# Band factors and band products of a graph attention layer, split by row blocks across the second adjacency sweep

## The chip, the cores and the metric

The program runs on one core of one Trainium2 chip. The metric is the device time in microseconds of a whole execution; a kernel's time is the median of its executions.

## The reference, cut to what matters

The input is a node matrix x of 3327 x 128 and a dense, non-negative weighted adjacency of 3327 x 3327 with few entries. A graph layer and a feed-forward layer with attention and experts follow each other. The change lies in the graph layer's attention, three heads of this form (h is the normalised x; adj without its diagonal is both node_adj and edge_adj):

```python
hW = h @ W
hp = (node_adj > 0) @ hW
hm = (node_adj < 0) @ hW
e_plus = leaky_relu(concatenate([hp, hm], axis=1) @ a, 0.2)[:, 0]
e_minus = leaky_relu(concatenate([hm, hp], axis=1) @ a, 0.2)[:, 0]
att = where(edge_adj > 0, e_plus[None, :], NEG_INF)
att = where(edge_adj < 0, e_minus[None, :], att)
att = softmax(att, axis=1)
head = att * edge_adj @ hW
```

Besides, node_support = adj @ h feeds two GRU cells. So per node and head there is one value e, and row i of the softmax needs the sum of exp(e_j) over the neighbours j of i.

## The kernel before, in words

The nodes are padded to 3328, 26 blocks of 128. The transposed adjacency is read in two sweeps of 26 tiles each (`SWEEPS`: output blocks 0 to 13, then 14 to 25); a tile is 128 rows by 1792 or 1536 columns in fp32, and a ring of four tile slots (`at`) is filled by SP's queue, which waits for `s_free`, the count of finished tiles.

`spmm_program` does the sweeps. For each tile VectorE takes out the diagonal where it crosses it (`clean`, L254) and makes two 0/1 masks, positive into `MASK`, which is kept, and negative into `mm` (`masks`, L260 and L263); `s_mask` counts them. TensorE multiplies the tile itself with H into `ps`, four or three pieces of 512 columns (`support`, L313), and the masks with U3 into `pe_e` (`edges`, L324), support first in odd tiles, edges first in even ones. At a sweep's end ScalarE copies `ps` to NS (L306) and VectorE copies `pe_e` to E (L294); TensorE begins the next sweep after both (`s_out`).

`edge_program` turns E into one column per block: 26 products with a selection matrix (L388), then leaky relu, the value's sign flip, and `ep`, the values by block and head (L399 to L403). It also finds out whether any value falls outside the bands' span or any adjacency entry is negative (L397, L404 to L411); the flag `signed` decides the branch behind it.

`bands_program` makes the sums of exponentials without a common shift: the span of e is cut into 12 bands, and each value has a factor in the one band that it falls into. VectorE and ScalarE make the factors of all 26 blocks and split each into three bf16 parts U (L454 to L463, Exp at L517); TensorE multiplies MASK with U, 26 x 26 products of 128 x 108 (L542); `s_sum` says when rows 0 to 15 and rows 16 to 25 are summed (`HALVES`). For each of these halves VectorE finds the logarithm of the sum (`shifts`, L488 to L508), and its result is spread over the partitions by 26 diagonal products (L473, L550). `merged_program` then goes through the adjacency a third time.

Instructions of one engine run in the order of the program; between engines only the semaphores order them. `step` chains VectorE's instructions by a semaphore.

Of the kernel before, what the change touches and what calls it, by code (L numbers as in the profile page):

```python
# [5 lines left out]
P = 128  # L6
# [4 lines left out]
HEADS = 3  # L11
# [14 lines left out]
HALVES = [(0, 16), (16, 10)]  # L26
AHEAD = 2
# [34 lines left out]
def pieces(cols, size=BANK):  # L62

    return [(a, min(size, cols - a)) for a in range(0, cols, size)]
# [146 lines left out]

def spmm_program(nc, t, T, MASK):
# [6 lines left out]
    with ExitStack() as ctx:  # L219
# [4 lines left out]
        ps = ctx.enter_context(nc.psum_tensor("a_ps", [P, 4 * BANK], F32))  # L224
        pe_e = ctx.enter_context(nc.psum_tensor("a_pe", [P, 4 * BANK], F32))
        s_tile = T["s_tile"]
        s_free, s_fix, s_mask, s_sum, s_out, s_dve = map(sem, ("free", "fix", "mask", "sum", "out", "dve"))
        s_tr, s_ht, s_u, s_uc, s_U, s_U3 = map(sem, ("tr", "ht", "u", "uc", "U", "U3"))
        block = ctx.enter_context(nc.Block())
        sweeps = [(i, first, nb, tiles(first, nb, i * NB)) for i, (first, nb) in enumerate(SWEEPS)]  # L230
        UBANK = 3 * BANK

# [14 lines left out]
        def _(v):  # L247
# [39 lines left out]
            for i, first, nb, todo in sweeps:  # L287
                for b in todo:
                    if b.n >= RING:
                        clean(b, first)  # L290
                        masks(b, first, nb)
                v.wait_ge(s_sum, i + 1)
                for k, (a, w) in enumerate(pieces(nb * P)):
                    m = v.tensor_copy(E[0:EP, first * P + a:first * P + a + w],  # L294
                                      pe_e[EP * (k % 2):EP * (k % 2) + EP, a:a + w])
                m.then_inc(s_out, 1)
            v.wait_ge(s_out, 2 * len(SWEEPS))

        @block.scalar
        def _(a):  # L300
            for k, (b0, nb) in enumerate(QCH):
                a.wait_ge(s_tr, k + 1)
                a.copy(HTR[:, b0 * P:(b0 + nb) * P], pe_e[:, (k % 3) * BANK:(k % 3) * BANK + nb * P]).then_inc(s_ht, 1)
            for i, first, nb, todo in sweeps:
                a.wait_ge(s_sum, i + 1)
                a.copy(NS[:, first * P:(first + nb) * P], ps[:, 0:nb * P]).then_inc(s_out, 1)  # L306
            a.wait_ge(s_out, 2 * len(SWEEPS))

        @block.tensor
        def _(pe):  # L310
            def support(b, nb):
                for a, w in pieces(nb * P):
# [44 lines left out]
            for i, first, nb, todo in sweeps:  # L357
                if i:
                    pe.wait_ge(s_out, 2 * i)
                for b in todo:  # L360
                    if b.n >= RING:
                        pe.wait_ge(s_mask, b.n + 1)
                        if b.n % 2:
                            support(b, nb)
                            edges(b, first, nb).then_inc(s_free, 1)
                        else:
                            edges(b, first, nb)
                            support(b, nb).then_inc(s_free, 1)
                pe.wait_ge(s_free, (i + 1) * NB)
                pe.sem_inc(s_sum, 1)  # L370


def edge_program(nc, t, T):


    E, Ecol, EcolN, ep = T["E"], T["Ecol"], T["EcolN"], T["ep"]
    with ExitStack() as ctx:
        sem = lambda name: ctx.enter_context(nc.semaphore("l_" + name))
        neg, out = (ctx.enter_context(nc.sbuf_tensor("l_" + n, [P, 1], F32)) for n in ("neg", "out"))
        low, high = (ctx.enter_context(nc.sbuf_tensor("l_" + n, [P, NB * HEADS], F32)) for n in ("low", "high"))  # L380
        ps = ctx.enter_context(nc.psum_tensor("l_ps", [P, 2, BANK], F32))
        s_col, s_dve, s_out, s_count = map(sem, ("col", "dve", "out", "count"))
        block = ctx.enter_context(nc.Block())

        @block.tensor
        def _(pe):
            for b in range(NB):
                m = pe.matmul(ps[:, 0, b * EROWS:(b + 1) * EROWS], E[0:EP, b * P:(b + 1) * P],  # L388
                              T["selE"][:], start=True, stop=True)
            m.then_inc(s_col, 1)  # L390
            pe.wait_ge(s_out, 1)
            pe.matmul(ps[0:1, 1, 0:1], out[:], T["ones"][:, 0:1], start=True, stop=True).then_inc(s_count, 1)

        @block.vector
        def _(v):
            step = chain(v, s_dve)
            v.tensor_reduce(neg[0:1, :], E[EW:EW + 1, :], AX, ALU.max)  # L397
            v.wait_ge(s_col, 1)
            step(v.tensor_copy(Ecol[:], ps[:, 0, 0:NB * EROWS]))  # L399
            step(v.scalar_tensor_tensor(Ecol[:], Ecol[:], ALPHA, Ecol[:], ALU.mult, ALU.max))  # L400
            v.tensor_scalar(EcolN[:], Ecol[:], -1.0, None, ALU.mult)
            plus = Ecol[:].rearrange("p (b e) -> p b e", e=EROWS)[:, :, 0:HEADS]
            step(v.tensor_copy(ep.rearrange("p (b h) -> p b h", h=HEADS), plus))  # L403
            v.tensor_scalar(low[:], ep, LOW, None, ALU.is_lt)  # L404
            step(v.tensor_scalar(high[:], ep, HIGH, None, ALU.is_ge))
            step(v.tensor_tensor(low[:], low[:], high[:], ALU.max))
            step(v.tensor_reduce(out[:], low[:], AX, ALU.max))
            v.sem_inc(s_out, 1)
            v.wait_ge(s_count, 1)
            step(v.tensor_tensor(neg[0:1, :], neg[0:1, :], ps[0:1, 1, 0:1], ALU.max))  # L410
            step(v.tensor_scalar(T["signed"][0:1, :], neg[0:1, :], 0.0, None, ALU.is_gt))  # L411


def bands_program(nc, t, T, MASK, ahead):
# [4 lines left out]
    NE3 = NB * HEADS  # L419
    U = room[:, 0:NB * PARTS * BCOLS // 2].bitcast(BF16).rearrange("p (b k c) -> p b k c", k=PARTS, c=BCOLS)  # L420
    at = [NB * PARTS * BCOLS // 2]
# [5 lines left out]
    value = part(NE3 * BANDS)  # L427
    held = SB[:, 0:HALVES[0][1] * BCOLS]
    L, NL, top, total = (T[k] for k in ("L", "NL", "top", "total"))
    with ExitStack() as ctx:  # L430
        sem = lambda name: T["sem"]("s_" + name)
        dg = ctx.enter_context(nc.sbuf_tensor("b_dg", [P, 2, HEADS, P], F32))
        ps = ctx.enter_context(nc.psum_tensor("b_ps", [P, 8, BANK], F32))
# [4 lines left out]
        edge, mid = T["edges"][:, 0:BANDS + 1], T["edges"][:, BANDS + 1:2 * BANDS + 1]  # L438
# [11 lines left out]
        def _(v):  # L450
            step = chain(v, s_dve)
            ge = SB[:, NE3 * BANDS:NE3 * (2 * BANDS + 1)].rearrange("p (n k) -> p n k", k=BANDS + 1)
            u, hot = cube(value, NE3), cube(SB, NE3)
            v.tensor_tensor(ge, ep.unsqueeze(2).to_broadcast([P, NE3, BANDS + 1]),  # L454
                            edge.unsqueeze(1).to_broadcast([P, NE3, BANDS + 1]), ALU.is_ge)
            step(v.tensor_tensor(u, bc3(ep, NE3), mid.unsqueeze(1).to_broadcast([P, NE3, BANDS]), ALU.subtract))
            v.tensor_scalar(value, value, 80.0, -80.0, ALU.min, ALU.max).then_inc(s_z, 1)
            step(v.tensor_tensor(hot, ge[:, :, 0:BANDS], ge[:, :, 1:BANDS + 1], ALU.subtract))
            v.wait_ge(s_exp, 1)
            step(v.tensor_tensor(u, u, hot, ALU.mult))  # L460
            flat = value.rearrange("p (b c) -> p b c", c=BCOLS)
            for k in range(PARTS):
                m = v.tensor_copy(U[:, :, k, :], flat)  # L463
                if k < PARTS - 1:
                    step(m)
                    step(v.tensor_tensor(flat, flat, U[:, :, k, :], ALU.subtract))
            m.then_inc(s_u, 1)
# [47 lines left out]
        def _(a):  # L515
            a.wait_ge(s_z, 1)
            a.activation(value, value, ACT.Exp).then_inc(s_exp, 1)  # L517
# [18 lines left out]
        def _(pe):  # L536
            pe.wait_ge(s_u, 1)
            for g, (first, nb) in enumerate(HALVES):
                for i in range(first, first + nb):
                    c = (i % 4) * PARTS * BCOLS  # L540
                    for j in range(NB):
                        m = pe.matmul(ps[:, i // 4, c:c + PARTS * BCOLS], MASK[:, j, i * P:(i + 1) * P],  # L542
                                      U[:, j].rearrange("p k c -> p (k c)"), start=(j == 0), stop=(j == NB - 1),
                                      skip_group_check=True)
                m.then_inc(s_sum, 1)
# [497 lines left out]
def positive_path(nc, t, T, room):  # L1043
# [3 lines left out]
    with nc.sbuf_tensor("NM", [P, HEADS, NP], F32) as NM:  # L1047
# [3 lines left out]
        bands_program(nc, t, T, room.bitcast(FP8).rearrange("p (b i) -> p b i", i=NP), slots[0:AHEAD])  # L1051
        merged_program(nc, t, T, slots, parts[2:6])
# [1066 lines left out]
def build(nc, t, out):  # L2119

    with ExitStack() as ctx:
# [7 lines left out]
        with ExitStack() as graph:  # L2129
# [19 lines left out]
            with ExitStack() as c1:  # L2149
                E = c1.enter_context(nc.sbuf_tensor("E", [P, NP], F32))  # L2150
                T["E"] = T["EST"] = E[:]
                with ExitStack() as c2:
# [8 lines left out]
                    with ExitStack() as c3:  # L2161
                        T["X"] = XR[:]
                        T["SQ"] = room[:, 0:NP].rearrange("p (b c) -> p b c", c=C)
                        norm_program(nc, t, T)
                    spmm_program(nc, t, T, room.bitcast(FP8).rearrange("p (b i) -> p b i", i=NP))
                    rest.close()
                    edge_program(nc, t, T)
# [4 lines left out]
                    with nc.If(signed < 1):  # L2172
                        positive_path(nc, t, T, room)
# [123 lines left out]
```

## Time and profile before

| | us |
|---|---|
| median of 3 runs | 1616.7 (1615.26 to 1622.78) |
| the profiled execution | 1617.27 |
| its span, first to last instruction | 1615.5 |
| TensorE busy (matmul) | 1432.0 |
| VectorE busy | 1073.3 |
| ScalarE busy | 664.4 |
| the two sweeps, about | 23 to 230 |
| edge columns and factors, about | 230 to 255 |
| band products and shifts, about | 255 to 319 |

In the rows below PE is TensorE's matmul, PEld its weight load, DVE VectorE, ACT ScalarE, SPq the transfer queue of SyncE. L12 is line 12 of the kernel. The granted clock (PEclk) is a share of 2.4 GHz; it takes the values 1.00 and 0.50, and a stretch with both shows a mean.

### The profile page before, as it was taken

To read this page: it belongs to the slowest core of one execution; us is meant where nothing else is said; L and a number is where in the kernel's file an instruction comes from. 1 tells how busy PE (TensorE), PEld (TensorE's weight loads), DVE (VectorE), ACT (ScalarE), POOL (GpSimd) and SP (SyncE) were. 2 spreads that over 40 slices of the span, in tenths; PEclk is the share of its full clock that TensorE was granted. 3 is DMA by queue.
4 is the path that set the end of the run, shared out by engine and by line. 5 is a ranking of instruction groups with operands and counts; after the bars stand their busy time and mean duration, and the time that the engine had idled before them with its cause. 6 is when DMAs were issued, how large, how long until landed. Compare 5 with 4: busy or idle time off the path is not lost. (4 is left out here: it accounts for less than half of the span.)

```text
span 1615.5 us, 23307 instructions
## 1 busy us (share of the span) xinstructions
PE 1432.0 (89%) x9630; PEld 713.1 (44%) x9630; DVE 1073.3 (66%) x1525; ACT 664.4 (41%) x599; POOL 100.9 (6%) x109
## 2 busy tenths in 40 slices
PE   4898996789999999999895787899989999889992
PEld 4343446334444444444343343333333333467772
DVE  5565643688888888888277868768686765035653
ACT  3000000487767767767255221333434444433330
POOL 0000000000000000000000000000000003500256
PEclk9899997989999999999897859999999999989996
DMA  4576730232232232220100235000000001111233
GB/s 162 186 257 198 251 118 2 109 149 85 85 127 84 85 125 87 85 85 0 45 0 27 100 75 178 2 2 1 2 2 2 2 1 59 44 53 53 71 87 101
DMA packets 58586, 128.67 MB, mean 80 GB/s; under 512 B 6853, under 2 KB 43757, under 8 KB 54765
## 3 DMA queue, kind: packets, MB, share of 16 engines
q1 hardware_dynamic: 55149, 120.31, 22.5%
q0 software_dynamic: 3328, 6.82, 1.4%
q8 instruction: 79, 1.29, 0.3%
q14 instruction: 30, 0.25, 0.0%
HBM read 109.52 MB, written 13.76 MB: 76 GB/s over the span
## 5 line engine op out<-in xcount | busy, mean ns | idle before, releaser
L650 PE MATMUL m_G<-room,m_hw 128*128 128x512 f32 (+1 forms) x1092 | 442.5, 565 | 6.5 <-DVE room L592 6.5
L650 PEld LDWEIGHTS m_G<-room,m_hw 128*128 128x128 f32 x1092 | 208.5, 191 | 242.5 <-issue 225.7
L1632 DVE TENSOR_REDUCE t_pm<-t_M 128x1 f32<-128x512 f32 (+3 forms) x392 | 232.9, 631 | 101.1 <-PE t_M L1472 64.5
L1589 ACT ACTIVATE t_pt<-t_S 128x2048 f32<-128x2048 f32 (+1 forms) x110 | 168.6, 1532 | 278.8 <-PE t_S L1525 181.1
L1472 PE MATMUL t_M<-KA,QA 96*32 96x512 bf16 (+3 forms) x1568 | 140.7, 382 | 28.3 <-DVE t_pm L1632 23.4
L313 PE MATMUL a_ps<-a_at,H 128*128 128x512 f32 (+1 forms) x364 | 158.1, 587 | 0.0
L592 DVE TENSOR_TENSOR room<-room 128x3328 f32<-128x3328 f32 x42 | 150.8, 3619 | 7.0 <-ACT room L620 4.4
L586 DVE TENSOR_SCALAR room<-NM,Ecol 128x3328 f32<-128x3328 f32 x52 | 101.6, 1953 | 65.9 <-PE m_G L650 64.1
L1472 PEld LDWEIGHTS t_M<-KA,QA 96*32 96x32 bf16 x1568 | 39.1, 96 | 168.1 <-DVE t_pm L1632 144.0
L1519 PE MATMUL t_S<-Q,K 32*128 32x512 f32 (+3 forms) x880 | 109.0, 565 | 3.8 <-ACT t_pt L1589 1.2
L622 ACT ACTIVATE room<-room 128x3328 f32<-128x3328 f32 x26 | 77.4, 2976 | 80.6 <-DVE room L586 80.6
L313 PEld LDWEIGHTS a_ps<-a_at,H 128*128 128x128 f32 x364 | 69.5, 197 | 83.9 <-issue 83.2
L1543 PE MATMUL t_O<-t_pt,V 128*32 128x512 f32 (+3 forms) x880 | 98.7, 524 | 0.6 <-ACT t_rec L1582 0.5
L1550 PE MATMUL t_D<-t_pt,ones 128*32 128x512 f32 (+3 forms) x880 | 97.5, 518 | 0.0
L625 ACT ACTIVATE room<-NM,EcolN 128x3328 f32<-128x3328 f32 x26 | 80.0, 3077 | 15.2 <-PE m_G L650 15.2
L620 ACT ACTIVATE room<-room 128x3328 f32<-128x3328 f32 x26 | 77.4, 2977 | 20.5 <-DVE room L586 20.5
L306 ACT COPY NS<-a_ps 128x1792 f32<-128x1792 f32 (+1 forms) x2 | 3.1, 1546 | 199.4 <-PEq L370 199.4
L1735 POOL DMA_INDIRECT xtable<-R,x_slot x52 | 50.1, 964 | 533.7 <-DVE x_slot L1829 518.4
L628 ACT ACTIVATE room<-room 128x3328 f32<-128x3328 f32 x26 | 77.4, 2978 | 0.8
L260 DVE TENSOR_SCALAR room<-a_at 128x1792 fp8e4<-128x1792 f32 (+1 forms) x52 | 53.4, 1026 | 36.0 <-DMA a_at<-in_adjT 35.1
L1938 DVE TENSOR_TENSOR e_hh<-e_sg,e_ps 128x341 f32<-128x341 f32 x66 | 33.7, 510 | 60.7 <-ACT e_sg L2005 51.4
L2005 ACT ACTIVATE e_sg<-e_ps 128x341 f32<-128x341 f32 x66 | 30.1, 457 | 90.0 <-PE e_ps L2075 90.0
(291 smaller groups left out, 1770.1 us busy)
## 6 DMA issues: line engine op xcount, KB each, us to landing
a_at<-in_adjT SPq DMA_DIRECT2D x26, 896.0 KB, 4.8
room<-in_adjT SPq DMA_DIRECT2D x14, 1664.0 KB, 6.7
a_at<-in_adjT SPq DMA_DIRECT2D x26, 768.0 KB, 4.3
XR<-in_adjT SPq DMA_DIRECT2D x6, 1664.0 KB, 7.0
H<-in_adjT SPq DMA_DIRECT2D x6, 1664.0 KB, 7.1
e_xt<-xtable SPq DMA_DIRECT2D x15, 256.0 KB, 3.1
ytable<-e_y SPq DMA_DIRECT2D x15, 256.0 KB, 2.4
q_cs<-in_rope SPq DMA_DIRECT2D x1, 3328.0 KB, 10.8
```

Source lines behind the costliest of these rows:

```text
L313: m = pe.matmul(ps[:, a:a + w], H[:, b.row, :], at[:, b.slot, a:a + w], start=b.start, stop=False, skip_group_check=True)
L586: v.tensor_scalar(ys[n % NY], NM[:, h, :], Ecol[:, b * EROWS + h:b * EROWS + h + 1], 0.0, ALU.add, ALU.min).then_inc(s_z, 1)
L592: v.tensor_tensor(ys[n % NY], ys[n % NY], slots[b % NA], ALU.mult).then_inc(s_w, 1)
L620: a.activation(ys[n % NY], ys[n % NY], ACT.Exp).then_inc(s_y, 1)
L625: a.activation(ys[(n + 2) % NY], NM[:, 2, :], ACT.Relu, scale=-1.0, bias=EcolN[:, b * EROWS + 2:b * EROWS + 3]).then_inc(s_relu, 1)
L650: m = pe.matmul(G[:, k, 0:w], hw[:, b % 2, h * C:(h + 1) * C], ys[n % NY][:, c0:c0 + w], start=(n == 0), stop=(n == HEADS * NB - 1), skip_ ...
L1472: m = pe.matmul(bank[r:r + HD, 0:w], QA[0:STACK, h, q + r:q + r + HD], KA[0:STACK, h // REP, kc * BANK:kc * BANK + w], start=True, stop=no ...
L1519: pe.matmul(S[:, h, col:w], K32[r, kb * P:(kb + 1) * P], Q32[r, q0 + col:q0 + w], start=True, stop=False, tile_position=(HD * h, 0))
L1543: pe.matmul(O[r, col:w], V[:, kb, g:g + HD], pt[:, n % 2, h, col:w], start=n == first[c], stop=False, skip_group_check=True, tile_position ...
L1550: m = pe.matmul(D[HD * h:HD * (h + 1), col:w], T["ones"][:, 0:HD], pt[:, n % 2, h, col:w], start=n == first[c], stop=False, skip_group_che ...
L1589: a.activation(pt[:, n % 2, :, col:w], S[:, :, col:w], ACT.Exp, scale=float(HD) ** -0.5).then_inc(s_e, 1)
L1632: v.tensor_reduce(pm[:, kc, h, s:s + 1], bank[:, 0:w], AX, ALU.max).then_inc(s_mr, 1)
```

## The change

The factors and products of row blocks 0 to 13 (`FIRST_ROWS`) are separated from those of blocks 14 to 25. The columns, the flag and the factors of the first 14 blocks are made inside sweep 1, VectorE's share in ten pieces behind the masks of ten tiles; the column products come after the sweep's fourth tile. Of the 26 x 14 products with these factors, 112 (rows 12 to 15 and 0 to 3) come at the end of `spmm_program`, around the column products of the other 12 blocks, and 252 at the beginning of `bands_program`, ahead of the wait for the other factors; the 26 x 12 products of the second factors follow. `edge_program` is gone, its work is in `spmm_program`. At the turn from sweep 0 to sweep 1 the first tile's masks are made ahead of the copies to E, ScalarE copies in pieces with a semaphore each, and TensorE's first tile begins with the support, piece by piece behind these copies. One PSUM tensor of 8 banks is held through both programs; the first factors lie in the free rows of XR.

```diff
+FIRST_ROWS = 14
+SOONER = [(12, 16), (0, 4)]
+LATER = [(4, 12), (16, 26)]
...
+def columns(v, step, T, j0, nb, src, wide, flag):
...
+    step(v.tensor_copy(x, src))
+    step(v.scalar_tensor_tensor(x, x, ALPHA, x, ALU.mult, ALU.max))
+    v.tensor_scalar(y, x, -1.0, None, ALU.mult)
...
+    step(v.tensor_copy(ep.rearrange("p (b h) -> p b h", h=HEADS), plus))
+    yield
+    v.tensor_scalar(low, ep, LOW, None, ALU.is_lt)
+    step(v.tensor_scalar(high, ep, HIGH, None, ALU.is_ge))
+    step(v.tensor_tensor(low, low, high, ALU.max))
+    step(v.tensor_reduce(flag, low, AX, ALU.max))
+    yield
...
+def band_factors(v, step, T, j0, nb, value, hot, ge, U, s_z, s_exp, s_u):
...
+    step(v.tensor_tensor(cube(value), ep.unsqueeze(2).to_broadcast([P, n, BANDS]),
+                         mid.unsqueeze(1).to_broadcast([P, n, BANDS]), ALU.subtract))
+    v.tensor_scalar(value, value, 80.0, -80.0, ALU.min, ALU.max).then_inc(s_z, 1)
+    yield
+    step(v.tensor_tensor(ge, ep.unsqueeze(2).to_broadcast([P, n, BANDS + 1]),
+                         edge.unsqueeze(1).to_broadcast([P, n, BANDS + 1]), ALU.is_ge))
+    yield
+    step(v.tensor_tensor(cube(hot), ge[:, :, 0:BANDS], ge[:, :, 1:BANDS + 1], ALU.subtract))
+    yield
+    v.wait_ge(s_exp, 1)
+    step(v.tensor_tensor(value, value, hot, ALU.mult))
+    yield
...
+    for k in range(PARTS):
+        m = v.tensor_copy(U[:, :, k, :], flat)
+        if k < PARTS - 1:
+            step(m)
+            step(v.tensor_tensor(flat, flat, U[:, :, k, :], ALU.subtract))
+            yield
+    m.then_inc(s_u, 1)
+    yield
...
+def band_products(pe, ps, MASK, U, rows, j0, j1):
...
+    for i in range(*rows):
+        c = (i % 4) * PARTS * BCOLS
+        for j in range(j0, j1):
+            m = pe.matmul(ps[:, i // 4, c:c + PARTS * BCOLS], MASK[:, j, i * P:(i + 1) * P],
+                          U[:, j - j0].rearrange("p k c -> p (k c)"), start=(j == 0 and i % 4 == 0),
+                          stop=(j == NB - 1), skip_group_check=True)
+    return m
... VectorE, sweep 1 of spmm_program
+            clean(todo[0], later)
+            masks(todo[0], later, some)
+            kept(0, first, nb)
+            early = first_columns()
+            for k, b in enumerate(todo[1:]):
+                clean(b, later)
+                masks(b, later, some)
+                if k >= 4:
+                    next(early, None)
+            kept(1, later, some)
+            v.tensor_reduce(neg[0:1, 1:2], E[EW:EW + 1, later * P:NP], AX, ALU.max)
+            v.wait_ge(s_col, 2)
...
+            for _ in columns(v, step, T, later, some, pe_e[:, UBANK:UBANK + some * EROWS], wide2, out[:, 1:2]):
+                pass
+            v.sem_inc(s_flag, 1)
... ScalarE
-                a.copy(NS[:, first * P:(first + nb) * P], ps[:, 0:nb * P]).then_inc(s_out, 1)
+                for at_, w in pieces(nb * P):
+                    a.copy(NS[:, first * P + at_:first * P + at_ + w], ps[:, at_:at_ + w]).then_inc(s_ns, 1)
+                if i == 0:
+                    a.wait_ge(s_z, 1)
+                    a.activation(value, value, ACT.Exp).then_inc(s_exp, 1)
... TensorE
+            pe.wait_ge(s_mask, b.n + 1)
+            support(b, nb, wait=True)
+            pe.wait_ge(s_out, total_out[0])
+            pe.wait_ge(s_ns, 4)
+            edges(b, first, nb).then_inc(s_free, 1)
+            for k, b in enumerate(todo[1:]):
+                tile(b, first, nb)
+                if k == 2:
+                    to_columns(ps[:, UBANK:UBANK + FIRST_ROWS * EROWS], 0, FIRST_ROWS)
+            pe.wait_ge(s_free, 2 * NB)
+            pe.sem_inc(s_sum, 1)
+            pe.wait_ge(s_factor, 1)
+            band_products(pe, both, MASK, U0, SOONER[0], 0, FIRST_ROWS)
+            pe.wait_ge(s_out, total_out[1])
+            to_columns(pe_e[:, UBANK:UBANK + nb * EROWS], first, nb)
+            pe.wait_ge(s_ns, 7)
+            band_products(pe, both, MASK, U0, SOONER[1], 0, FIRST_ROWS)
+            pe.wait_ge(s_flag, 1)
+            for k in range(2):
+                m = pe.matmul(pe_e[0:1, UBANK + COUNT:UBANK + COUNT + 1], out[:, k:k + 1], T["ones"][:, 0:1],
+                              start=k == 0, stop=k == 1)
+            m.then_inc(s_count, 1)
... TensorE, bands_program
+            for rows in LATER:
+                band_products(pe, ps, MASK, U0, rows, 0, FIRST_ROWS)
             pe.wait_ge(s_u, 1)
-            for g, (first, nb) in enumerate(HALVES):
+            for first, nb in HALVES:
+                m = band_products(pe, ps, MASK, U1, (first, first + nb), FIRST_ROWS, NB)
                 m.then_inc(s_sum, 1)
```

## Rows read from the trace of the kernel before

**Rows 1.** Stretches of the span: length, busy us per engine (instructions), PEclk, DMA share, GB/s

```profile
146.00:230.00 84.00, 83.42 (x308) 33.20 (x306) 47.98 (x61) 0.45 (x1) 0.00 (x0) 0.98 0.65 207
230.00:255.00 25.00, 9.52 (x59) 9.36 (x60) 16.58 (x24) 3.26 (x3) 0.00 (x0) 0.59 0.00 1
255.00:293.00 38.00, 34.35 (x674) 34.19 (x672) 12.02 (x24) 3.49 (x4) 0.00 (x0) 0.95 0.08 26
```

**Rows 2.** Timeline at the sweeps' turn: start us, length us, what [idle before <-releaser]

```profile
129.48 30.80 SPq L242 DMA_DIRECT2D a_at<-in_adjT  x8
...
139.80 0.27 PE L324 MATMUL a_pe<-a_mm,U 128*32 128x256 fp8e4 x1
140.33 1.65 ACT L306 COPY NS<-a_ps 128x1792 f32<-128x1792 f32 x1 [111.84 <-PEq L370]
140.33 2.53 DVE L294 COPY E<-a_pe 64x512 f32<-64x512 f32 x4 [7.84 <-PEq L370]
...
145.06 0.58 PE L324 MATMUL a_pe<-room,U 128*32 128x512 fp8e4 x1 [4.89 <-DVE a_mm L263]
...
146.03 7.04 PE L313 MATMUL a_ps<-a_at,H 128*128 128x512 f32 x12
...
153.97 5.42 PE L313 MATMUL a_ps<-a_at,H 128*128 128x512 f32 x12
```

**Rows 3.** Timeline from the last edge products to the shifts' second half

```profile
229.03 0.38 PE L324 MATMUL a_pe<-room,U 128*32 128x512 fp8e4 x1
...
229.55 2.08 DVE L294 COPY E<-a_pe 64x512 f32<-64x512 f32 x3 [6.85 <-PEq L370]
...
232.17 3.61 DVE L397 TENSOR_REDUCE l_neg<-E 1x1 f32<-1x3328 f32 x1 [0.53 <-PEq L219]
232.17 8.97 PE L388 MATMUL l_ps<-selE,E 64*128 64x6 f32 x52 [2.75 <-PEq L219]
241.17 0.32 DVE L399 COPY Ecol<-l_ps 128x156 f32<-128x156 f32 x1 [5.40 <-PE l_ps L388]
...
243.24 0.19 PE L392 MATMUL l_ps<-ones,l_out 128*1 128x1 f32 x2 [2.10 <-DVEq L408]
...
244.99 1.22 DVE L454 TENSOR_TENSOR XR<-rowed,edges 128x1014 f32<-128x1014 f32 x1 [1.21 <-PEq L377]
...
254.63 34.72 PE L542 MATMUL b_ps<-H,room 128*128 128x108 bf16 x676 [11.21 <-DVE H L463]
276.79 2.15 DVE L488 TENSOR_REDUCE XR<-b_ps 128x144 f32<-128x432 f32 x4 [22.21 <-PE b_ps L542]
...
286.66 0.19 DVE L508 TENSOR_SCALAR rowed<-rowed 128x48 f32<-128x48 f32 x1
...
289.46 1.41 DVE L488 TENSOR_REDUCE XR<-b_ps 128x144 f32<-128x432 f32 x3 [2.62 <-PE b_ps L542]
```

**Rows 4.** Stretches: column products alone (two rows), TensorE alone (three rows)

```profile
232.10:234.60 2.50, 2.43 (x22) 2.46 (x23) 1.00 0.00 0
235.00:241.00 6.00, 6.00 (x29) 6.00 (x29) 0.50 0.01 3
...
30.50:33.00 2.50, 2.50 (x25) 1.00 0.00 0
33.50:39.00 5.50, 5.50 (x27) 0.50 0.01 3
...
140.20:142.00 1.80, 0.00 (x0) 1.00 0.45 65
```

**Rows 5.** Groups of one form: ScalarE's 512-column copy, busy us, mean ns

```profile
L303 ACT COPY HT<-a_pe 128x512 f32<-128x512 f32 x6 | 3.3, 590 | 8.1 <-PE a_pe L338 8.1
```

**Rows 6.** Timeline near sweep 1's end: a mask, and edge products

```profile
219.28 0.95 DVE L263 TENSOR_SCALAR a_mm<-a_at 128x1536 fp8e4<-128x1536 f32 x1
...
222.49 0.39 PE L324 MATMUL a_pe<-room,U 128*32 128x512 fp8e4 x1
...
228.81 0.39 PE L324 MATMUL a_pe<-a_mm,U 128*32 128x512 fp8e4 x1
```

More of the change, by code:

```diff
@@ L223, in spmm_program @@
         uc, U, Ub = tile("uc", [P, 2, HEADS]), tile("U", [P, NB, EROWS]), tile("Ub", [P, NB, EROWS], BF16)
-        ps = ctx.enter_context(nc.psum_tensor("a_ps", [P, 4 * BANK], F32))
-        pe_e = ctx.enter_context(nc.psum_tensor("a_pe", [P, 4 * BANK], F32))
+        both = T["banks"]
+        ps, pe_e = (both[:, k:k + 4, :].rearrange("p k c -> p (k c)") for k in (0, 4))
+        neg, out = (ctx.enter_context(nc.sbuf_tensor("l_" + n, [P, 2], F32)) for n in ("neg", "out"))
         s_tile = T["s_tile"]
@@ L231, in spmm_program @@
         UBANK = 3 * BANK
+        x0 = T["XRows"]
+        n0 = FIRST_ROWS * HEADS
+        COUNT = 128
+        total_out = [4, 7]
+        value, hot, ge = x0[:, 0:n0 * BANDS], x0[:, n0 * BANDS:2 * n0 * BANDS], x0[:, 2 * n0 * BANDS:n0 * (3 * BANDS + 1)]
+        wide = [x0[:, n0 * (3 * BANDS + 1 + k):n0 * (3 * BANDS + 2 + k)] for k in range(2)]
+        U0 = first_factors(T)
         @block.sync
@@ L286, in _, with kept @@
                 masks(b, first, nb)
[L287 to L291, printed above, removed]
+            def kept(i, first, nb):
                 v.wait_ge(s_sum, i + 1)
                 for k, (a, w) in enumerate(pieces(nb * P)):
-                    m = v.tensor_copy(E[0:EP, first * P + a:first * P + a + w],
-                                      pe_e[EP * (k % 2):EP * (k % 2) + EP, a:a + w])
-                m.then_inc(s_out, 1)
@@ L297, in _, with first_columns @@
-            v.wait_ge(s_out, 2 * len(SWEEPS))
+                    v.tensor_copy(E[0:EP, first * P + a:first * P + a + w],
+                                  pe_e[EP * (k % 2):EP * (k % 2) + EP, a:a + w]).then_inc(s_out, 1)
+                v.wait_ge(s_out, total_out[i])
+            def first_columns():
+                v.wait_ge(s_col, 1)
+                yield from columns(v, step, T, 0, FIRST_ROWS, ps[:, UBANK:UBANK + FIRST_ROWS * EROWS], wide, out[:, 0:1])
+                step(v.tensor_reduce(neg[0:1, 0:1], E[EW:EW + 1, 0:FIRST_ROWS * P], AX, ALU.max))
+                yield
+                yield from band_factors(v, step, T, 0, FIRST_ROWS, value, hot, ge, U0, s_z, s_exp, s_factor)
@@ new lines, in _ @@
+            _, first, nb, todo = sweeps[0]
+            for b in todo[RING:]:
+                clean(b, first)
+                masks(b, first, nb)
+            _, later, some, todo = sweeps[1]
+            clean(todo[0], later)
[7 more added lines that the diff above has]
+                    next(early, None)
@@ L356, in _ @@
                 edges(b, first, nb).then_inc(s_free, 1)
[L357 to L370, printed above, removed]
@@ L373, in edge_program @@
[L373 to L411, printed above, removed]
@@ new lines, in tile, with to_columns @@
+            def tile(b, first, nb):
+                pe.wait_ge(s_mask, b.n + 1)
+                if b.n % 2:
+                    support(b, nb)
+                    edges(b, first, nb).then_inc(s_free, 1)
+                else:
+                    edges(b, first, nb)
+                    support(b, nb).then_inc(s_free, 1)
+            def to_columns(o, first, nb):
+                for b in range(nb):
+                    m = pe.matmul(o[:, b * EROWS:(b + 1) * EROWS], E[0:EP, (first + b) * P:(first + b + 1) * P],
+                                  T["selE"][:], start=True, stop=True)
+                m.then_inc(s_col, 1)
@@ new lines, in _ @@
+            for b in todo[RING:]:
+                tile(b, first, nb)
+            pe.wait_ge(s_free, NB)
+            pe.sem_inc(s_sum, 1)
+            _, first, nb, todo = sweeps[1]
+            b = todo[0]
+            pe.wait_ge(s_mask, b.n + 1)
+            support(b, nb, wait=True)
+            pe.wait_ge(s_out, total_out[0])
+            pe.wait_ge(s_ns, 4)
+            edges(b, first, nb).then_inc(s_free, 1)
+            for k, b in enumerate(todo[1:]):
+                tile(b, first, nb)
+                if k == 2:
+                    to_columns(ps[:, UBANK:UBANK + FIRST_ROWS * EROWS], 0, FIRST_ROWS)
@@ L426, in bands_program @@
     work = part(HALVES[0][1] * BCOLS)
-    value = part(NE3 * BANDS)
+    value = part(HALVES[0][1] * BCOLS)
+    late = NR1 * HEADS
     held = SB[:, 0:HALVES[0][1] * BCOLS]
@@ L437, in bands_program @@
         bc3 = lambda x, n: x.unsqueeze(2).to_broadcast([P, n, BANDS])
-        edge, mid = T["edges"][:, 0:BANDS + 1], T["edges"][:, BANDS + 1:2 * BANDS + 1]
+        mid = T["edges"][:, BANDS + 1:2 * BANDS + 1]
         cube = lambda x, n: x[:, 0:n * BANDS].rearrange("p (n k) -> p n k", k=BANDS)
@@ L451, in _ @@
             step = chain(v, s_dve)
[L452 to L467, printed above, removed]
+            hot, ge = SB[:, 0:late * BANDS], SB[:, late * BANDS:late * (2 * BANDS + 1)]
+            for _ in band_factors(v, step, T, FIRST_ROWS, NR1, value[:, 0:late * BANDS], hot, ge, U1, s_z, s_exp, s_u):
+                pass
             def diagonals(blocks):
@@ L516, in _ @@
             a.wait_ge(s_z, 1)
-            a.activation(value, value, ACT.Exp).then_inc(s_exp, 1)
+            a.activation(value[:, 0:late * BANDS], value[:, 0:late * BANDS], ACT.Exp).then_inc(s_exp, 1)
             def spread_out(blocks):
@@ L1040, in settle, with positive_path @@
         engine.nop()
-def positive_path(nc, t, T, room):
+def positive_path(nc, t, T, room, held):
     settle(nc)
```

49 lines of the change are left out of this document (34 added, 15 removed).

## The prediction

> **What bounds the kernel now.** I read the busy time by stage first [rows 1]. In the second sweep (146 to 230 us) TensorE is busy 83.42 of 84 us: the array sets the pace, and VectorE, at 47.98 us, has 36 us to spare. From 230 to 255 TensorE is busy for only 9.52 of 25 us. From 255 to 293 it is busy again, 34.35 of 38 us, with the band products. So the loss that a reordering can get at is the 25 us between sweep and products, and a smaller hole between the sweeps.
>
> The timeline of that hole comes second [rows 2]. The last edge product of sweep 0 ends at 139.80 + 0.27 = 140.07. ScalarE and VectorE start copying the sums out at 140.33; VectorE ends at 142.86, and only then masks the first tile of sweep 1. TensorE restarts at 145.06, and slowly: its next twelve support instructions take 7.04 us where the twelve from 153.97 take 5.42.
>
> The timeline of the long gap comes third [rows 3]. Call the end of the last edge product T = 229.03 + 0.38 = 229.41. E is copied until 231.63, the block ends, 52 array instructions make the edge columns (232.17 to 241.14), VectorE works on them from 241.17, one count goes through TensorE at 243.24, VectorE begins the factors at 244.99, and the first band product stands at 254.63. The first 416 products let VectorE start at 276.79, the other 260 at 289.46; in between VectorE finishes the first half at 286.66 + 0.19 = 286.85 and waits 2.62 us. Nothing behind the row at 289.46 is edited, so the change is worth what that row moves.
>
> **Unit prices.** 260 products between 276.79 and 289.46 are 48.7 ns each. The first 416 should then take 20.26 us but took 276.79 - 254.63 = 22.16: a start at the lower clock costs 1.9 us [rows 3]. A column product is two array instructions; 22 to 23 of them ran in 2.5 us at granted clock 1.00 (0.114 us each) and 29 in 6.0 us at 0.50 (0.207 us) [rows 4].
>
> **Part 1, the hole between the sweeps.** The mask of tile 26 moves ahead of the copies. It costs 145.06 - 142.86 = 2.2 us of VectorE, inside the 7.84 us that it stood idle before its copies [rows 2]; its transfer is issued at 129.48, and what is queued behind it are those copies. TensorE now begins with the tile's support instead of its edges, and waits only for ScalarE's first copied piece: 0.59 us [rows 5], so 140.33 + 0.59 + about 0.1 = 141.0. Six instructions at 5.42/12 = 0.45 us end at 143.7 (later pieces come every 0.59 us and are used up every 0.90). The edges need all copies (142.86) and take half of 153.97 - 146.03 - 7.04 = 0.90 us: 144.15. Tile 27's mask stands behind the E copies: 142.86 + 2.2 = 145.1, a wait of 1 us. Its support ends at 147.8, the edges of 27 and 28 at 148.7, where the trace of before has 153.97. Gain 5.3 us, of which 2.0 us is clock: (7.04 - 5.42) plus half the edges again. Bounds: 3.3 if the clock falls in these waits of 0.9 and 1.0 us, 5.3 if not. I take 5.3, since the granted clock was still 1.00 until 142.0, 1.9 us into the old gap [rows 4].
>
> **Part 2, inside the second sweep.** TensorE gets 14 blocks of column products after tile 29, all on its path: 28 x 0.114 = 3.2 us. At the lower clock throughout, 28 x 0.207 = 5.8, plus 2.0 for the restart of the tiles behind: 7.8. I take 3.2. The old long run of such products, begun at 30.5, was still at 1.00 until 33.0 and at 0.50 from 33.5 [rows 4]; the stretch behind T, idling and column products, kept 1.00 until 234.6, 5.2 us on [rows 3, 4]. A run of 3.2 lies between them, nearer the first, so a fall behind it (2.0) belongs to my own case's range, and I leave it out of the value because of the dense tiles on both sides.
>
> VectorE gets the first columns, half the maximum and the first factors in ten pieces, one behind each tile's masks. By share of blocks (14 of 26): columns (243.24 - 241.17 = 2.1) x 0.54 = 1.1 (at most 2.1, if the fixed cost is all), maximum 3.61 x 0.54 = 1.9, factors (254.63 - 244.99 = 9.64) x 0.54 = 5.2 (at most 9.6) [rows 3]. That is 8.2 us, at most 13.6, over ten tiles, against 36 us idle [rows 1]. A tile's masks are ready at 219.28 + 0.95 = 220.23 and first used at 222.49 or later [rows 6]: 2.3 us in hand, and no piece is larger than 1.9. Of the added waits, the one for the columns stands ahead of the masks of tile 32 on; TensorE, which keeps VectorE waiting there, has tiles 30 and 31 to do first, 2 x 3.2 us, against a piece of about 1 us and masks of 2.2. So I cost this at nothing. ScalarE's Exp and its wait stand ahead of the copies of sweep 1, which come 60 us later: nothing. SP's loads are released by finished tiles as before, none is added or moved. The common PSUM tensor and the other start flags add no instruction: nothing.
>
> So T comes 5.3 - 3.2 = 2.1 us earlier (bounds: 4.5 later to 2.1 earlier).
>
> **Part 3, from T on.** TensorE starts 56 products at T + 0.1: 2.73 us, to 2.8. The E copies end at T + 2.2, so the wait for them is covered. 24 column instructions: 2.74 us (4.97 at the lower clock), to 5.6. The next 56 products: to 8.3; VectorE's columns behind them take 2.1 at most and are ready at 7.7, covered. From count to next program 244.99 - 243.24 = 1.75, plus 0.1 for two more instructions: T + 10.15, where before it was T + 15.58. There 252 products need only the early factors and start at once; the other factors (9.64 x 12/26 = 4.5 us, at most 9.6) lie beside their 12.3 us. After 252 + 192 = 444 products, 21.6 us, the first 16 rows are summed: T + 31.8, before T + 47.38. What is late next is VectorE: the last 120 products need 5.8 us, its first half 286.85 - 276.79 = 10.06. So its second half starts at T + 31.9 + 10.06 = T + 41.95, before T + 60.05: 18.1 us. Cover gone, the late factors cost 4.5 more.
>
> From this I take one slow restart of the products, 1.9 us: tiny products, 2.7 us of dense ones and 1.85 us of idling follow each other here, and in the old trace the clock fell between 5.2 and 5.6 us after T, over idling and tiny products [rows 3, 4].
>
> **A rule of the skill.** The 27 instructions from 33.5 to 39.0 fill that window wholly, and the granted clock in it is 0.50 (1.2 GHz), while it was 1.00 (2.4 GHz) up to 33.0 [rows 4]. The Trainium skill ("TensorE: Matmul & The Clock Gate", section "What's actually happening") says the clock follows how busy TensorE has recently been, activity lifting the throttle. By that rule, with busy as the profile lists it, both runs of column products would keep the full clock, as in rival B; the trace does not agree.
>
> **Sum.** 2.1 + 18.1 - 1.9 = 18.3 us. The profiled execution took 1617.27 us in all (span 1615.5), so 1599.0; the median of the runs, 1616.7, is 0.6 us lower, which I leave inside the rounding.
>
> **Rivals.**
> B, the clock holds everywhere: 20.2 us gained, 1597.1. For it: the two runs of column products are short, 3.2 and 2.7 us. Against: the old long run lost its clock after 2.5 to 3.0 us.
> C, the clock falls at each place: 2.0 at the hole, 2.6 + 2.0 in the sweep, 2.2 at the second columns, and the 1.9 already counted: 18.3 - 8.8 = 9.5, 1607.8. Against it: each gap is shorter than the ones in which a fall stands.
> D, the change does not do what it says: the early products do not start with the new program (TensorE is held at the branch or for instructions), so the second factors are waited for after all: 4.5 us, 1603.5. For it: the trace shows no TensorE restart behind this branch that was not waiting on data.
> E, slower than before: VectorE's ten pieces make the masks late, TensorE idles in the sweep and does the tiles at the lower clock. Two tiles take 228.81 - 222.49 = 6.32 us [rows 6], so one takes 3.16, and about as much again at the lower clock; it decides from six such tiles on (6 x 3.16 = 19), and with all 22 after tile 29 it is 70 - 18 us slower, 1668. At eight it is 1617.3 - 18.3 + 25 = 1624. Against it: 2.3 us in hand per tile, and a slowed TensorE gives VectorE time to catch up.
>
> **How the numbers follow.** My case 0.52 (1597 to 1602, with the one fall in the sweep or without), B 0.18, C and its halves 0.17 (1602 to 1609), D 0.07, E 0.03, and 0.03 for what I don't see. The range 1595 to 1607 takes in B with 2 us more and most of C; it leaves E, the end of C and the unseen out. Half a per cent of 1616.7 is 8.1 us, about what can be told from no change. Faster by more (below 1608.6): all but part of C, E and the unseen, 0.91. Within: 0.06. Slower: 0.03.
>
> **What would show it.** Right: TensorE restarts about 1 us after sweep 0 ends, on ScalarE's copy; in sweep 1 no TensorE idling on masks after tile 28, and one run of 28 tiny instructions of 3 to 4 us; from the last edge product to the first row reduction 32 to 34 us instead of 47.4; VectorE's two halves back to back, without the wait of 2.62; the program behind it as long as before. Wrong: waits of TensorE for masks, a stretch at 0.50 behind the column products of the sweep, the first band product of the new program waiting for the second factors, or a second VectorE half that still waits for products.

## The result, and the profile after

The changed kernel takes 1598.69 us in the median of 4 runs (1595.53 to 1599.98), the kernel before 1615.98 (1614.02 to 1622.78): a ratio of 0.9883, 95% interval 0.985 to 0.9916. The forecast was 1599.0. In the profiled executions the spans are 1615.5 and 1598.0 us. Where the 17.5 us between them lie, by the starts of rows that answer each other: 0.5 ahead of sweep 0's end, 0.1 in the second sweep, 17.7 from the last edge product to the second half of the shifts, 0.3 from there to the next program, and 1.1 given back in the 1297 us behind it.

The timeline of the changed kernel from the sweeps' turn on (start us, length us, engine, line; the rows that answer [rows 2]):

```profile
139.87 1.84 ACT L413 COPY NS<-a_ps 128x512 f32<-128x512 f32 x4 [110.70 <-PEq L486]
139.87 2.58 DVE L368 COPY E<-a_ps 64x512 f32<-64x512 f32 x4 [3.27 <-PEq L486]
...
140.59 2.81 PE L424 MATMUL a_ps<-a_at,H 128*128 128x512 f32 x6 [0.88 <-ACT NS L413]
...
144.69 2.84 PE L424 MATMUL a_ps<-a_at,H 128*128 128x512 f32 x6 [0.74 <-DVE a_mm L341]
...
148.43 5.42 PE L424 MATMUL a_ps<-a_at,H 128*128 128x512 f32 x12
...
154.32 3.29 PE L479 MATMUL a_ps<-selE,E 64*128 64x6 f32 x28
...
158.32 6.82 PE L424 MATMUL a_ps<-a_at,H 128*128 128x512 f32 x12
```

TensorE restarts 0.72 us after ScalarE's copies begin, where it was 4.73 us, and waits once more, 0.74 us, for tile 27's mask. The granted clock holds through both waits (length, TensorE busy, PEclk, DMA share, GB/s):

```profile
139.00:154.00 15.00, 13.38 (x55) 1.00 0.65 208
```

The pair of support runs that began 153.97 - 140.33 = 13.64 us after the copies now begins at 148.43 - 139.87 = 8.56: 5.1 us gained. The column products (L479) take 3.29 us. But the twelve support instructions behind them take 6.82 us instead of 5.42. The granted clock says why (same columns):

```profile
156.00:157.00 1.00, 1.00 (x11) 1.00 0.83 332
157.00:158.00 1.00, 1.00 (x12) 0.88 0.85 356
158.00:161.00 3.00, 3.00 (x5) 0.50 0.03 5
161.00:162.00 1.00, 1.00 (x4) 0.91 0.00 0
162.00:165.00 3.00, 3.00 (x8) 1.00 0.50 127
```

TensorE is busy through all of it, and the clock is at 0.50 from shortly before 158 to shortly after 161.

From the last edge product on (the rows that answer [rows 3]):

```profile
228.47 0.38 PE L435 MATMUL a_ps<-a_mm,U 128*32 128x512 fp8e4 x1
...
229.01 2.87 PE L268 MATMUL a_ps<-XR,room 128*128 128x108 bf16 x56 [0.15 <-PE a_ps L435]
...
231.81 2.84 PE L479 MATMUL a_ps<-selE,E 64*128 64x6 f32 x24
...
234.58 2.88 PE L268 MATMUL a_ps<-XR,room 128*128 128x108 bf16 x56
...
237.40 0.24 PE L508 MATMUL a_ps<-ones,l_out 128*1 128x1 f32 x4
...
239.28 0.61 DVE L240 TENSOR_TENSOR H<-rowed,edges 128x432 f32<-128x432 f32 x1 [1.22 <-PEq L287]
...
239.34 12.37 PE L268 MATMUL a_ps<-XR,room 128*128 128x108 bf16 x252 [1.70 <-PEq L287]
...
244.31 0.39 DVE L254 CAST H<-H 128x432 bf16<-128x432 f32 x1
...
261.05 2.15 DVE L576 TENSOR_REDUCE XR<-a_ps 128x144 f32<-128x432 f32 x4 [16.35 <-PE a_ps L268]
...
271.15 1.41 DVE L576 TENSOR_REDUCE XR<-a_ps 128x144 f32<-128x432 f32 x3
```

T is 228.85. Early products, column products and early products follow each other without a hole; 1.7 us pass at the end of the program and the branch; then 252 products run at once, at 12.37/252 = 49 ns each, while the second factors are finished at 244.70. The first half is reduced at T + 32.2, the second at T + 42.3, with no wait ahead of it in the bracket: VectorE comes straight from its first half.

### The profile page after: what moved, and what is told of

Its sections match the earlier page's. It is cut to its first block and busy times, and to the rows that moved or that the text cites. A ratio compares the mean times of both kernels' runs of the same rounds, so it can differ in the third digit from the quotient of the medians.

```text
span 1598.0 us, 23335 instructions
## 1 busy us (share of the span) xinstructions
PE 1427.6 (89%) x9632; PEld 707.2 (44%) x9632; DVE 1075.9 (67%) x1545; ACT 665.0 (42%) x605; POOL 101.0 (6%) x109
## 3 DMA queue, kind: packets, MB, share of 16 engines
q0 software_dynamic: 3328, 6.82, 1.4%
## 5 line engine op out<-in xcount | busy, mean ns | idle before, releaser
L710 ACT ACTIVATE room<-NM,EcolN 128x3328 f32<-128x3328 f32 x26 | 80.0, 3077 | 15.2 <-PE m_G L735 15.2
L413 ACT COPY NS<-a_ps 128x512 f32<-128x512 f32 (+1 forms) x7 | 3.4, 566 | 168.8 <-PEq L486 110.7
```

Source lines behind the costliest of these rows:

```text
L710: a.activation(ys[(n + 2) % NY], NM[:, 2, :], ACT.Relu, scale=-1.0, bias=EcolN[:, b * EROWS + 2:b * EROWS + 3]).then_inc(s_relu, 1)
```

## The experiments

The stages of every profiled execution, worked out from the starts of the same rows: A from ScalarE's copies at the end of sweep 0 to the last edge product; B and C from there to the first and the second row reduction; "low" the places in A to C where the granted clock stood at 0.50 while TensorE worked. The ratio is to the kernel before on the same chip.

| run | median us | ratio, 95% | A | B | C | low |
|---|---|---|---|---|---|---|
| before | 1615.98 | | 89.1 | 47.4 | 60.0 | turn; columns and first products |
| changed | 1598.7 | 0.9883 (0.985 to 0.9916) | 89.0 | 32.2 | 42.3 | columns in the sweep |
| e1 | 1612.9 | 0.9977 (0.9963 to 0.9991) | 84.0 | 49.0 | 61.7 | columns (earlier) and first products |
| e2 | 1605.7 | 0.992 (0.9889 to 0.9952) | 95.5 | 35.0 | 45.1 | turn; sweep, 6.8 us; end |
| e3 | 1601.4 | 0.99 (0.9869 to 0.9932) | 88.8 | 35.3 | 45.4 | end, twice |
| e4 | 1601.9 | 0.9902 (0.9864 to 0.9939) | 89.0 | 37.5 | 47.6 | sweep; end |
| e5 | 1594.0 | 0.9873 (0.9851 to 0.9896) | 89.0 | 25.4 | 38.1 | sweep |
| e7 | 1604.7 | 0.9948 (0.9921 to 0.9974) | 89.0 | 38.8 | 48.9 | sweep; first products |
| e8 | 1601.3 | 0.9909 (0.9881 to 0.9936) | 92.9 | 32.2 | 42.3 | none |
| e9 (changed) | 1598.9 | 0.9903 (0.988 to 0.9927) | 89.0 | 34.9 | 45.0 | sweep; end |
| e10 | 1594.1 | 0.9862 (0.9844 to 0.9881) | 87.5 | 28.6 | 41.3 | end, twice |
| e11 | 1594.0 | 0.9866 (0.9847 to 0.9884) | 87.5 | 27.0 | 38.3 | none |
| e12 (e5) | 1594.3 | 0.9866 (0.9846 to 0.9885) | 89.0 | 27.0 | 39.7 | sweep; end |

**e1, the turn alone**, put into the kernel before: the masks of the first tile ahead of the copies to E, and

```diff
+                    a.copy(NS[:, first * P + at_:first * P + at_ + w], ps[:, at_:at_ + w]).then_inc(s_ns, 1)
...
+                        if i and at_ == 0:
+                            support(b, nb, wait=True)
+                            pe.wait_ge(s_out, total_out[0])
+                            pe.wait_ge(s_ns, 4)
+                            edges(b, first, nb).then_inc(s_free, 1)
```

> The kernel before, with the turn between the sweeps alone changed (mask of the first tile ahead of the copies, ScalarE's copies in four pieces, first tile's support behind them piece by piece). Theory: TensorE restarts 0.7 to 0.9 us after sweep 0 ends, at granted clock 1.00, and the fourth pair of support runs begins about 5.1 us earlier than before; nothing eats this later, so the whole execution is 5 us shorter, 1611. Rival (the second sweep is paced by its loads, so an earlier start only makes TensorE wait in it): the sweep ends where it ended, 0 to 1 us gained.

A falls from 89.1 to 84.0: the 5.1 us are there and nothing in the sweep eats them. Yet 1.7 us of them are lost again behind T, where B grows from 47.4 to 49.0. The whole execution is 3.7 us shorter by the ratio (1616.19 x 0.0023), and not 5. The granted clock of e1:

```profile
228.00:229.00 1.00, 1.00 (x10) 0.78 0.00 0
229.00:230.00 1.00, 1.00 (x6) 0.50 0.00 0
```

It has fallen by 229, 4 us after this T (224.98), where before it held for 5.2 us; so more of the 52 array instructions of the column products ran at the lower clock.

**e2, the old turn** in the changed kernel: copies first, then the first tile's masks, and `tile(b, first, nb)` in place of the new beginning.

> The changed kernel with the old turn (copies first, then the first tile's masks, edges first); ScalarE's copies stay in pieces. Theory: 5.1 us longer than the changed kernel, about 1604, the sweep's own clock fall behind the column products unchanged. Rival (the turn's gain was eaten in the sweep): as the changed kernel, 1599.

A is 6.5 us longer. The turn makes 4.9 us of it: the pair of support runs begins 152.60 - 139.18 = 13.42 us after the copies, where the changed kernel has 8.56. The rest goes with a longer low stretch behind the column products, 6.8 us where the changed kernel's first profile has about 3.4; the expectation had this fall unchanged. C is 2.7 us longer too, with the clock low at the end, and the median is 7 us above the changed kernel's. The rival of both e1 and e2 is out: the turn's gain is not lost in a sweep paced by its loads.

**e3, the column products spread** over seven tiles:

```diff
-                if k == 2:
-                    to_columns(ps[:, UBANK:UBANK + FIRST_ROWS * EROWS], 0, FIRST_ROWS)
+                if 2 <= k < 9:
+                    to_columns(ps[:, UBANK + 2 * (k - 2) * EROWS:UBANK + 2 * (k - 1) * EROWS],
+                               2 * (k - 2), 2, k == 8)
```

> The changed kernel with the 14 blocks of column products of the second sweep in seven pairs of blocks, one pair behind each of seven tiles, instead of in one run; VectorE's ten pieces begin six tiles later. Theory (the run of 3.3 us of tiny products is what lowered the clock): granted clock 1.00 through the whole second sweep, its end 2.0 us earlier than in the changed kernel, time about 1597. Rival (the clock falls for the waits at the turn before it, or wherever that stretch lies): a stretch at 0.50 stays, and the time is 1599.

The clock came as forecast, the time did not (stretches of e3, TensorE alone):

```profile
139.00:154.00 15.00, 13.38 (x53) 1.00 0.66 207
154.00:184.00 30.00, 30.00 (x126) 1.00 0.66 210
184.00:229.60 45.60, 45.60 (x177) 1.00 0.63 205
236.00:238.00 2.00, 2.00 (x26) 0.50 0.00 0
243.00:245.00 2.00, 2.00 (x26) 0.50 0.00 0
```

The clock holds at 1.00 through the sweep, behind the same two waits at the turn; so in this profile the waits alone did not lower it. With e10 and e11 below there are three profiles with the run split and no fall in the sweep, against seven falls in eight with the run in one piece; so the fall hangs on the unbroken run, though it does not come in every execution. But A gains 0.2 us instead of 2.0, because each further interruption of the tiles costs time. The sweeps of e3 and e10 both keep the clock at 1.00, with seven interruptions and two: A is 88.79 and 87.54 us, so five more cost 1.25 us, 0.25 each. And this execution lost the clock twice at the end. As a version, e3 is no better than the changed kernel.

**e4, none early**: `SOONER` empty, `LATER = [(0, 16), (16, 26)]`.

> The changed kernel without the 112 products at the end of the sweep program; they stand at the head of the next one. The number of products is the same. Theory (they fill the waits for the copies of E and for VectorE's columns, and hold the clock up): the first half's row reduction comes 3.6 us later after the last edge product if the clock holds, 5.5 to 8 us if it falls over the tiny products and the gap: 1603 to 1606. Rival (only their number counts, not their place): no change, 1599.

B and C are 5.3 us longer than in the changed kernel's profile, with the clock low at the end. TensorE's waits say what the early products fill (who waited for whom: us in total, times, longest):

```profile
PE a_ps L479 <- DVE E L368: 2.4, 1, 2.4
PE a_ps L506 <- DVEq L399: 1.8, 1, 1.8
```

The waits are 2.4 us for the copies of E and 1.8 for VectorE's columns. The remaining 1.1 us goes with the low clock, which is an inference from the stretches and not measured by itself. The place of the 112 products counts, not their number alone. The median of e4's two runs, 1601.9, lies 3.2 us above the changed kernel's and below the 1603 to 1606 forecast; in the profile the programs behind, which no run edits, took about 4 us less than in the changed kernel's.

**e7, the products held**: `pe.wait_ge(s_u, 1)` ahead of the 252 products.

> The changed kernel with the wait for the second factors ahead of all products behind the branch, so that nothing hides these factors. Theory (the 252 early products hide all of them): the first half's row reduction comes 5.4 us later after the last edge product (239.3 to 244.7 in the changed kernel is the factors' length), 1.9 more if the clock falls in the longer gap: time 1604 to 1606. Rival (the gain came from elsewhere, the product order is of no weight): no change, 1599.

The first of them in e7's timeline:

```profile
244.25 13.59 PE L268 MATMUL a_ps<-XR,room 128*128 128x108 bf16 x252 [7.11 <-DVE H L254]
```

TensorE waits 7.11 us for the second factors, 5.4 more than the 1.7 at the branch, and starts at the lower clock: 13.59 us for what took 12.37. B is 6.6 us longer, and the median is 5.8 us above that of e9 on the same chip. So the factors' hiding is worth 5.4 us and 1.2 of clock.

**e8, more on VectorE**: `v.tensor_tensor(x0[:, 1700:2560], h0, h0, ALU.add)` behind the masks of each of 21 tiles.

> The changed kernel with an addition of 128x860 of no use on VectorE behind the masks of each of the 21 last tiles of the second sweep, about 1.1 us each, 23 us in all. Theory (VectorE has that time to spare in the sweep, and each mask is 2 to 3 us ahead of its use): no wait of TensorE for masks, the sweep as long as in the changed kernel within 0.5 us, time 1599. Rival (the ten pieces already use up what VectorE has in hand, so that TensorE waits as soon as more is put there): TensorE waits for masks, up to 1.1 us per tile and the lower clock behind it, 5 to 25 us longer.

This expectation missed: TensorE does wait for masks, as the rival said, but the median is only 2.4 us above that of e9 on the same chip, where the rival gave 5 to 25. TensorE's waits for masks in e8 (us in total, times, longest):

```profile
PE a_ps L426 <- DVE a_mm L341: 2.7, 4, 0.8
PE a_ps L437 <- DVE a_mm L341: 2.0, 4, 0.7
```

The stretch of the ten pieces in e8 (length, then busy us and instructions of PE, PEld, DVE, ACT, POOL, then PEclk) has VectorE full:

```profile
164.00:200.00 36.00, 32.03 (x119) 11.69 (x119) 35.14 (x45) 0.62 (x1) 0.00 (x0) 1.00 0.67 212
```

The same stretch of the changed kernel, and what is left of its sweep:

```profile
164.00:200.00 36.00, 36.00 (x141) 14.29 (x140) 27.02 (x37) 0.63 (x1) 0.00 (x0) 1.00 0.78 250
200.00:229.00 29.00, 28.85 (x110) 11.24 (x109) 13.75 (x17) 0.01 (x1) 0.00 (x0) 1.00 0.54 175
```

The same stretch of the kernel before:

```profile
164.00:200.00 36.00, 36.00 (x140) 14.18 (x140) 22.19 (x28) 0.00 (x0) 0.00 (x0) 1.00 0.79 249
```

In the changed kernel VectorE is busy 27.0 of the 36 us from 164 to 200, and only 13.8 of 29 behind them. In the kernel before it had 13.8 us idle in this stretch; the other 22 of the 36 us that the prediction took as spare lie outside it, where few of the pieces stand. A is 3.9 us longer than in the changed kernel, though this execution kept the clock at 1.00 all through A, with the one run of 28 in it; against e10, which kept it too, A is 5.3 us longer.

**e9, the changed kernel again**, unedited.

> The changed kernel once more, unedited. Theory A (which of the low stretches, the column products in the sweep, those at its end or the gap at the branch, loses the clock is decided by where it falls in time, and differs from execution to execution): half-clock stretches stand at other places than in the first profile, and the stage from sweep 0's end to the second half of the shifts differs from 131.3 us by about 2 us for each. Theory B (the run in the sweep is the one that is too long): one stretch at 0.50 behind the column products in the sweep, none at the end, 131.3 us again within 0.3.

Stretches of this second profile, TensorE alone:

```profile
159.00:160.00 1.00, 1.00 (x3) 0.72 0.06 16
160.00:161.00 1.00, 1.00 (x2) 0.50 0.00 0
233.00:234.00 1.00, 1.00 (x11) 1.00 0.00 0
234.00:235.00 1.00, 1.00 (x9) 0.77 0.00 0
235.00:236.00 1.00, 1.00 (x10) 0.50 0.00 0
240.00:241.00 1.00, 0.84 (x12) 0.50 0.00 0
```

Each theory is half right. The low stretch behind the sweep's column products is there again, and so it is in seven of the eight profiles with the one run of 28 (e8 is the eighth); but the end, at 1.00 in the first profile, is at 0.50 here from the second column products to the branch, and C is 2.7 us longer. With the same program, then, a place may lose the clock in one execution and keep it in the next. The Trainium skill ("TensorE: Matmul & The Clock Gate", section "What's actually happening") says that the number of slow matmuls at a kernel's start differs from run to run of the same kernel. These two profiles show a like difference for a fall late in the program: 0 and 2.7 us at the end.

**e5, the first rows first**, and **e12**, the same again:

```diff
-            for rows in LATER:
-                band_products(pe, ps, MASK, U0, rows, 0, FIRST_ROWS)
-            pe.wait_ge(s_u, 1)
-            for first, nb in HALVES:
+            for g, (first, nb) in enumerate(HALVES):
+                band_products(pe, ps, MASK, U0, LATER[g], 0, FIRST_ROWS)
+                if g == 0:
+                    pe.wait_ge(s_u, 1)
```

> The changed kernel with its later products in another order: rows 4 to 11 with the first factors, then rows 0 to 15 with the second, which closes the first half; then rows 16 to 25 with both. Theory (behind the change the second half of the shifts waits for VectorE's own first half, 10 us, not for products): the first half's row reduction comes 6.8 us earlier (304 products behind the branch instead of 444), the second half starts when the last product is done, 4.0 us earlier than in the changed kernel: 38.2 us after the last edge product instead of 42.3, and the time is 4 us less. Rival (the products set the second half's start anyway, or the second factors come too late for products that now need them after 112 others): no gain.

> The kernel of e5 once more, unedited, as the level for the two beside it: 127.1 us from sweep 0's end to the second half, or 2 to 3 us more if the end loses the clock this time, as the changed kernel did in its second profile.

VectorE's two row reductions in e5's timeline:

```profile
253.78 2.15 DVE L576 TENSOR_REDUCE XR<-a_ps 128x144 f32<-128x432 f32 x4 [9.58 <-PE a_ps L268]
...
266.44 1.41 DVE L576 TENSOR_REDUCE XR<-a_ps 128x144 f32<-128x432 f32 x3 [2.60 <-PE a_ps L268]
```

The first half starts 6.8 us earlier, and the second waits for products again (2.60 us), as it did before the change: C is 38.1 where the changed kernel has 42.3, 4.2 us less where 4.0 were forecast. e12's end lost the clock, as its expectation allowed: A and C make 128.7 us where e5 has 127.1. Beside e9 on the same chip the median of e5 is 4.9 us lower, and every run of e5 (up to 1595.05) lies below every run of e9 (from 1596.44). This version beats both kernels.

**e10, two runs** of seven blocks in the sweep, on top of e5, and **e11, two runs at the end too**:

```diff
+                if k in (2, 4):
+                    b0 = 7 * (k // 2 - 1)
+                    to_columns(ps[:, UBANK + b0 * EROWS:UBANK + (b0 + 7) * EROWS], b0, 7, k == 4)
... e11
+            to_columns(pe_e[:, UBANK:UBANK + 6 * EROWS], first, 6, False)
+            pe.wait_ge(s_ns, 7)
+            band_products(pe, both, MASK, U0, SOONER[1], 0, FIRST_ROWS)
+            to_columns(pe_e[:, UBANK + 6 * EROWS:UBANK + nb * EROWS], first + 6, nb - 6)
+            band_products(pe, both, MASK, U0, SOONER[2], 0, FIRST_ROWS)
```

> The kernel of e5 with the sweep's column products in two runs of seven blocks, a pair of tiles apart, instead of one of fourteen; VectorE's pieces begin two tiles later. Theory (the one run of 3.3 us is what mostly loses the clock, two of 1.7 us don't, and one more interruption costs 0.3 us, from the 1.8 us that six more cost in e3): granted clock 1.00 through the second sweep, 87.3 us from the end of sweep 0 to the last edge product where e5 has 89.0, time 1.7 us below e5. Rival (the cost of a low stretch only moves, as in e3, or two runs lose the clock as well): 89 us, no gain.

> As e10, and at the end of the sweep program too the column products of the last 12 blocks in two runs of six, with 28 products between them and 56 behind them; 84 and 28 of the other products stand ahead of the wait for the second factors. Theory: no stretch at 0.50 between sweep 0's end and the last product but for the gap at the branch; 38.1 to 38.4 us from the last edge product to the second half, as in e5's profile, but in every execution, so the median is 0 to 1.5 us below e10. Rival (the end loses the clock at the gap of the branch, whatever stands before it): as e10.

Stretches of e11, TensorE alone:

```profile
154.00:165.00 11.00, 11.00 (x66) 1.00 0.66 213
...
227.60:237.50 9.90, 9.75 (x164) 1.00 0.01 3
237.50:266.00 28.50, 26.61 (x547) 1.00 0.01 2
```

A is 87.5 in both, 1.5 us less than in e12 and close to the 87.3 forecast, with the clock at 1.00 throughout A. e10's end lost the clock twice, so its gain in A is gone again by the second row reduction. e11 keeps the clock to the last product, and A and C together are 125.8 us against 128.7 in e12 and 128.8 in e10. That it would do so in every execution, as its expectation says, one profile can't show. The medians don't show a gain: 1594.0 (e11), 1594.1 (e10) and 1594.3 (e12), so the 1.7 us forecast for e10 did not come. In e11's profile the programs behind took 2.4 us longer than in the other two, and over all profiles here that rest, which no run edits, lies between 1291.5 and 1297.6 us. So e11's gain is seen in the stage and not in the whole.

## Why the prediction was right, and where it was not

- **The turn**: 5.3 us forecast, 5.1 in e1, 5.1 in the changed kernel's rows, with the clock at 1.00 as assumed.
- **The column products in the sweep**: 3.2 forecast, 3.29 measured; but here a step failed. I took no fall of the clock behind them, because of the dense tiles on both sides, and it fell in seven of eight profiles. It costs about 1.75 us (A of e12 less A of e10, 1.5, and 0.25 for e10's second interruption); 2.0 had been named as its price. The sweep brought T 0.1 us forward instead of 2.1. The prediction was not of one mind here: it named such a stretch as a sign of being wrong, and yet let its own case include one.
- **VectorE's pieces cost nothing**: TensorE waits for no mask behind tile 27, as forecast. The reason was too generous: the time to spare was a sum over the sweep, and e8 shows that the stretch of the pieces has little left.
- **From T on**: the next program forecast for T + 10.15, measured at 239.34 - 228.85 = 10.5; first half 31.8 and 32.2; second half, at full clock, 41.95 and 42.3. The hiding of the factors (5.4 us, e7), the filled waits (4.2 us, e4) and VectorE as the next bound (e5) are each shown by a run that undoes or removes them. At full clock the first two are worth 9.6 of the 15.2 us by which B fell, if they add up. What is left has no run of its own: by the rows, 24 array instructions of column products stand behind T where 52 stood (2.84 us for 8.97), and there is one program boundary less.
- **One slow restart at the end**, 1.9 us: absent in the first profile, there in the second as 2.7. It is not a step that is right or wrong, but one that differs between executions: of the five profiles with this end (the changed kernel, e2, e3, e8, e9) three have it, at 2.7 to 3.1 us by C, which is 1.7 on the average.
- **The sum**, 18.3, against 17.3 in the medians. In the first profile the fall that I had not counted (in the sweep) and the one that I had (at the end) nearly cancelled: from the start of ScalarE's copies to the second half it gains 17.8 us. e9, with both, has 15.1 us between the same rows. So the figure is nearer than its steps were, and that much of it is luck.
- **Rivals**: B (no fall) occurred in neither profile of the changed kernel. It can occur with the single run of 28, since e8 kept the clock; e11 shows a whole stage without a fall, with e5's order. C occurred in part, at two of its places in e9 and e4. D is out: products start with the program, and e7 gives its price, 6.6 instead of 4.5. Of the 2.1 us between, 0.9 is the factors themselves (5.4 us where the share of blocks gave 4.5), and 1.2 is the clock, which I had left out. E did not occur; e8 shows its beginning, 4.7 us of waits with about 23 us of added work, without the clock falling.

The cause of the spread of the untouched rest, 6 us between executions, stays open; no run here was made for it.

## What to carry to other kernels

A chain between two long stages can be split by rows, so that one part's small steps run beside the other part's big ones; then look for what is late next, here VectorE's first half, which the order of the products decided (e5, another 4.2 us in the stage and 4.9 in the medians). Count an engine's spare time in the stretch where the new work will stand, not over the stage. And on a scale of 2 us read the stages from several profiles: the same program loses TensorE's clock at different places.

## What the runs showed of the hardware

Behind a run of 28 small array instructions of 3.29 us, with TensorE listed as busy throughout, the granted clock fell from 1.00 to 0.50 in seven of eight profiles (e8 kept it). Behind two runs of half the length, a pair of tiles apart, it fell in none of two (e10, e11), and behind seven short ones in none of one (e3). One such fall cost about 1.75 us. Each further interruption of the tiles by such a run cost 0.25 us beyond its own instructions (A of e3 against A of e10, both at 1.00).
